# First attention: residual from the scaled rows instead of a stored normalised input

## The diff under test

ScalarE no longer forms `vn` from x. VectorE works out a second factor per row, `(1 + EPS_RMS - EPS_LN / (var + EPS_LN)) ** 0.5`, the inverse of the second norm's scale, and takes the residual as `h * factor + product`, one instruction for each of the four blocks of a group. `h` is kept in three buffers until then, the roots in four instead of two, and the offset is for `h` only. GpSimd's waits follow the new users.

```diff
@@ buffers
-    pin, roots_of = sb("pin", [128, 3, PG]), [sb(f"root{i}", [128, 3, PG]) for i in range(2)]
-    off = [sb(f"off{i}", [128, 2, PG]) for i in range(2)]
+    ve, inv = sb("ve", [128, PG]), sb("inv", [128, PG])
+    pin, roots_of = sb("pin", [128, 3, PG]), [sb(f"root{i}", [128, 3, PG]) for i in range(4)]
+    off = [sb(f"off{i}", [128, PG]) for i in range(2)]
...
-    h = sb("h", [128, PG, C])
+    hs = [sb(f"h{i}", [128, PG, C]) for i in range(3)]
@@ prepare_pool
-        pool.memset(cube[:, :, :], -0.5).then_inc(setup, 1)
+        pool.memset(cube[:, 0, :], 0.5).then_inc(setup, 1)
+        pool.memset(cube[:, 1:3, :], -0.5).then_inc(setup, 1)
@@ ScalarE
             act.wait_ge(*off_ready.now(i))
-            act.wait_ge(*pe_hT.before(i))
+            act.wait_ge(*pe_hT.before(i, turns=3))
+            act.wait_ge(*x2_ready.before(i, turns=3))
             for p in range(PG):
-                act.activation(h[:, p, :], xt(i, p), ACT.Identity, bias=off[i % 2][:, 1, p:p + 1],
-                               scale=roots_of[i % 2][:, 1, p:p + 1]).then_inc(h_ready.sem, 1)
-
-        def head_vn(i):
...
-            for p in range(PG):
-                act.activation(vt(i, p), xt(i, p), ACT.Identity, bias=off[i % 2][:, 0, p:p + 1],
-                               scale=roots_of[i % 2][:, 0, p:p + 1]).then_inc(vn_ready.sem, 1)
+                act.activation(hs[i % 3][:, p, :], xt(i, p), ACT.Identity, bias=off[i % 2][:, p:p + 1],
+                               scale=roots_of[i % 4][:, 1, p:p + 1]).then_inc(h_ready.sem, 1)
...
         def step(g, b, h):
-            head_vn(g + 1)
             head_T(g + 1)
@@ VectorE, head_stats
-            dve.tensor_scalar(pin[:, 1, :], pin[:, 0, :], 1.0 + EPS_RMS, -EPS_LN, ALU.mult, ALU.add).then_inc(in_ready.sem, 1)
+            dve.reciprocal(inv[:, :], ve[:, :]).then_inc(inv_ready.sem, 1)
+            dve.tensor_scalar(pin[:, 1, :], ve[:, :], 1.0 + EPS_RMS, -EPS_LN, ALU.mult, ALU.add).then_inc(in_ready.sem, 1)
+            dve.wait_ge(*inv_ready.now(i))
+            dve.tensor_scalar(pin[:, 0, :], inv[:, :], -EPS_LN, 1.0 + EPS_RMS, ALU.mult, ALU.add).then_inc(in_ready.sem, 1)
@@ VectorE, out_x2
-            dve.wait_ge(*vn_ready.now(i, PG - 1))
-            vg = vn[:, bass.ds(i * PG, PG), :]
-            dve.tensor_tensor(vg, bO0.rearrange("n (p c) -> n p c", p=PG), vg, ALU.add).then_inc(x2_ready.sem, 1)
+            dve.wait_ge(*h_ready.now(i, PG - 1))
+            dve.wait_ge(*root_ready.now(i))
+            for p in range(PG):
+                dve.scalar_tensor_tensor(out=vt(i, p), in0=hs[i % 3][:, p, :], scalar=roots_of[i % 4][:, 0, p:p + 1],
+                                         in1=bO0[:, C * p:C * p + C], op0=ALU.mult, op1=ALU.add).then_inc(x2_ready.sem, 1)
@@ GpSimd, roots
             if runs(g + 2):
-                pool.wait_ge(*in_ready.now(g + 2))
-                pool.wait_ge(*vn_ready.before(g + 2, turns=2))
-                pool.wait_ge(*h_ready.before(g + 2, turns=2))
-                pool.wait_ge(*off_ready.before(g + 2, turns=2))
+                pool.wait_ge(*in_ready.now(g + 2, 1))
+                pool.wait_ge(*h_ready.before(g + 2, turns=4))
+                pool.wait_ge(*off_ready.before(g + 2, turns=4))
+                pool.wait_ge(*x2_ready.before(g + 2, turns=4))
             if runs(g - 2):
                 pool.wait_ge(*ms_ready.now(g - 2))
-                pool.wait_ge(*flat_ready.before(g - 2, turns=2))
-            pool.tensor_tensor(roots_of[g % 2][:, lo:hi, :], pin[:, lo:hi, :], cube[:, lo:hi, :], ALU.pow).then_inc(root_ready.sem, 1)
+                pool.wait_ge(*flat_ready.before(g - 2, turns=4))
+            pool.tensor_tensor(roots_of[(g + 2) % 4][:, lo:hi, :], pin[:, lo:hi, :], cube[:, lo:hi, :], ALU.pow).then_inc(root_ready.sem, 1)
```

More of the change, by code:

```diff
@@ L1545, in attention_parts @@
     T.signals(ctx, nc, "a1t")
-    bn, part, vs_ready, in_ready = sig("bn", PG), sig("part", PG), sig("vs"), sig("in")
+    bn, part, vs_ready, inv_ready, in_ready = sig("bn", PG), sig("part", PG), sig("vs"), sig("inv"), sig("in", 2)
     off_ready = sig("off_ready")
@@ L1551, in attention_parts @@
     rc_ready, y_ready = sig("rc_ready"), sig("y_ready", 2)
-    x2_ready, ms_ready = sig("x2_ready"), sig("ms_ready")
-    dve_signals = [bn, part, vs_ready, in_ready, off_ready, turned, r_ready, mx_ready, s_ready,
+    x2_ready, ms_ready = sig("x2_ready", PG), sig("ms_ready")
+    dve_signals = [bn, part, vs_ready, inv_ready, in_ready, off_ready, turned, r_ready, mx_ready, s_ready,
                    rc_ready, y_ready, x2_ready, ms_ready] + R.dve_signals
@@ L1557, in attention_parts @@
     yT_ready, fT_ready = sig("yT_ready"), sig("fT_ready")
-    vn_ready, h_ready, sq_ready, flat_ready = [sig(n, PG) for n in ("vn_ready", "h_ready", "sq_ready", "flat_ready")]
-    act_signals = [vn_ready, hT_ready, v_ready, pt_ready, q_ready, k_ready, yT_ready, fT_ready,
+    h_ready, sq_ready, flat_ready = [sig(n, PG) for n in ("h_ready", "sq_ready", "flat_ready")]
+    act_signals = [hT_ready, v_ready, pt_ready, q_ready, k_ready, yT_ready, fT_ready,
                    h_ready, sq_ready, flat_ready] + R.act_signals
@@ L1580, in prepare_pool @@
             pool.memset(vs[i][:, :, :, :], 0.0).then_inc(setup, 1)
-        pool.wait_ge(setup, 5)
+        pool.wait_ge(setup, 6)
         for kv in range(KV1):
@@ L1584, in prepare_pool @@
                 pool.memset(vs[i][64 * kv:64 * kv + 64, :, kv, D1:D1 + 1], 1.0).then_inc(setup, 1)
-        pool.wait_ge(setup, 9)
+        pool.wait_ge(setup, 10)
     def prepare_dve(dve):
@@ L1630, in head_T @@
             for p in range(PG):
-                ins = pe.transpose(bT[:, 128 * p:128 * p + 128], h[:, p, :], ident[:, :])
+                ins = pe.transpose(bT[:, 128 * p:128 * p + 128], hs[i % 3][:, p, :], ident[:, :])
             ins.then_inc(pe_hT.sem, 1)
@@ L1770, in head_T @@
                 act.wait_ge(*later)
-                act.wait_ge(setup, 9)
+                act.wait_ge(setup, 10)
             act.wait_ge(*pe_hT.now(i))
@@ L1821, in head_h @@
             act.wait_ge(*off_ready.now(i))
-            act.wait_ge(*pe_hT.before(i))
+            act.wait_ge(*pe_hT.before(i, turns=3))
+            act.wait_ge(*x2_ready.before(i, turns=3))
             for p in range(PG):
-                act.activation(h[:, p, :], xt(i, p), ACT.Identity, bias=off[i % 2][:, 1, p:p + 1],
-                               scale=roots_of[i % 2][:, 1, p:p + 1]).then_inc(h_ready.sem, 1)
-        def head_vn(i):
-            if not runs(i):
-                return
-            act.wait_ge(*off_ready.now(i))
-            for p in range(PG):
-                act.activation(vt(i, p), xt(i, p), ACT.Identity, bias=off[i % 2][:, 0, p:p + 1],
-                               scale=roots_of[i % 2][:, 0, p:p + 1]).then_inc(vn_ready.sem, 1)
+                act.activation(hs[i % 3][:, p, :], xt(i, p), ACT.Identity, bias=off[i % 2][:, p:p + 1],
+                               scale=roots_of[i % 4][:, 1, p:p + 1]).then_inc(h_ready.sem, 1)
         def out_squares(i):
@@ L1838, in out_squares @@
                 return
-            act.wait_ge(*x2_ready.now(i))
+            act.wait_ge(*x2_ready.now(i, PG - 1))
             act.wait_ge(*ms_ready.before(i))
@@ L1852, in out_flat @@
             for p in range(PG):
-                act.activation(flat[b // 2][:, PG * (b % 2) + p, 0:C], vt(i, p), ACT.Copy, scale=roots_of[i % 2][:, 2, p:p + 1]).then_inc(flat_ready.sem, 1)
+                act.activation(flat[b // 2][:, PG * (b % 2) + p, 0:C], vt(i, p), ACT.Copy, scale=roots_of[i % 4][:, 2, p:p + 1]).then_inc(flat_ready.sem, 1)
         def flat_T(i):
@@ L1888, in head_stats @@
                 return
-            norm_stats(dve, lambda p: xt(i, p), st, mv, pin[:, 0, :], bn, part, vs_ready, i, EPS_LN, gate,
+            norm_stats(dve, lambda p: xt(i, p), st, mv, ve, bn, part, vs_ready, i, EPS_LN, gate,
                        [root_ready.before(i), x_ready.now(i, 2)])
             dve.wait_ge(*vs_ready.now(i))
-            dve.tensor_scalar(pin[:, 1, :], pin[:, 0, :], 1.0 + EPS_RMS, -EPS_LN, ALU.mult, ALU.add).then_inc(in_ready.sem, 1)
+            dve.reciprocal(inv[:, :], ve[:, :]).then_inc(inv_ready.sem, 1)
+            dve.tensor_scalar(pin[:, 1, :], ve[:, :], 1.0 + EPS_RMS, -EPS_LN, ALU.mult, ALU.add).then_inc(in_ready.sem, 1)
+            dve.wait_ge(*inv_ready.now(i))
+            dve.tensor_scalar(pin[:, 0, :], inv[:, :], -EPS_LN, 1.0 + EPS_RMS, ALU.mult, ALU.add).then_inc(in_ready.sem, 1)
         def head_off(i):
@@ L1897, in head_off @@
             dve.wait_ge(*root_ready.now(i))
-            dve.wait_ge(*vn_ready.before(i, turns=2))
             dve.wait_ge(*h_ready.before(i, turns=2))
-            m = mv[:, :, 0]
-            dve.scalar_tensor_tensor(out=off[i % 2][:, :, :], in0=bass.AP(m.tensor, m.offset, [m.ap[0], [0, 2], m.ap[1]]), scalar=-1.0,
-                                     in1=roots_of[i % 2][:, 0:2, :], op0=ALU.mult, op1=ALU.mult).then_inc(off_ready.sem, 1)
```

(2 more changed lines are left out.)

## The program it belongs to

```python
def _layernorm(x, axis=-1, eps=1e-05):
    m = jnp.mean(x, axis=axis, keepdims=True)
    v = jnp.var(x, axis=axis, keepdims=True)
    return (x - m) / jnp.sqrt(v + eps)

# layer 2, with v0 = _layernorm(x):
h = _rmsnorm(v0, ln1_w)            # v * rsqrt(mean(v*v) + 1e-6) * w
q, k, v = h @ wq.T, h @ wk.T, h @ wv.T      # rotated, causal softmax, 4 heads of 32
v0 = v0 + y @ wo.T
flat = _rmsnorm(v0, ln2_w)
probs = softmax(flat @ router_w.T)          # top 2 of 8 experts per row
...
x = x + _L0_ffn_ref(_layernorm(x), ...)
```

## Where the time went without the edit

| | before |
|---|---|
| time, median of 3 (us) | 1431.46 |
| lowest and highest (us) | 1427.86, 1432.95 |
| profiled execution: time, span (us) | 1429.35, 1427.3 |
| PE matmul busy (us, share) | 1154.3, 81% |
| VectorE (DVE) busy | 991.3, 69% |
| ScalarE (ACT) busy | 694.0, 49% |
| GpSimd (POOL) busy | 868.2, 61% |
| vn formed by ScalarE: times, median of one (ns), first and last start (us) | 64, 484, 270.6, 495.5 |

### Profiler output for the unedited kernel

One profiled execution on the slowest core, in us unless ns is written; L12 is line 12 of the kernel. 1 busy time (PEld: TensorE's weight loads), 2 busy tenths in 40 slices (PEclk: granted clock), 3 DMA queues, 4 the chain that ended last, 5 costly groups with the idle time before them and its releaser, 6 DMA issues. The chain is left out here.

```text
span 1427.3 us, 33176 instructions
## 1 busy us (share of the span) xinstructions
PE 1154.3 (81%) x9205; PEld 957.5 (67%) x9205; DVE 991.3 (69%) x3903; ACT 694.0 (49%) x1789; POOL 868.2 (61%) x754
## 2 busy tenths in 40 slices
PE   6999999667677741999999993787774199999996
PEld 4776666556676641888888882454543199989995
DVE  4999999978787744577767664878775345565555
ACT  5766666457877831333333331333332145455553
POOL 3567676554477676344444441267777568887887
PEclk9999999899999975999999997777676599999999
DMA  6400000000011112566565673244332245555554
GB/s 186 68 2 2 1 2 2 1 1 24 22 37 41 35 49 79 180 198 199 189 203 192 193 220 108 67 139 121 99 116 63 81 57 72 69 66 67 74 67 46
DMA packets 126253, 122.61 MB, mean 86 GB/s; under 512 B 16576, under 2 KB 108096, under 8 KB 126128
## 3 DMA queue, kind: packets, MB, share of 16 engines
q1 hardware_dynamic: 92720, 85.65, 21.4%
q0 software_dynamic: 32960, 35.36, 12.7%
q10 hardware_dynamic: 448, 0.10, 0.0%
HBM read 76.71 MB, written 44.34 MB: 85 GB/s over the span
## 5 line engine op out<-in xcount | busy, mean ns | idle before, releaser
L2851 POOL DMA_INDIRECT out<-m_yb,m_dsti x142 | 227.5, 1602 | 64.3 <-DVE m_yb L2951 27.4
L2151 POOL DMA_INDIRECT rows<-m_yb,m_dsti x135 | 129.2, 957 | 170.1 <-DVE m_dsti L2282 148.5
L2227 ACT ACTIVATE m_sg<-psum 128x256 f32<-128x256 f32 (+3 forms) x216 | 79.6, 369 | 179.5 <-PE psum L2180 175.5
L1375 POOL DMA_INDIRECT dispatch<-g_flat,g1r_pos x128 | 129.5, 1012 | 51.6 <-issue 32.7
L1117 POOL DMA_INDIRECT dispatch<-common_v,a1r_pos x128 | 125.0, 976 | 52.9 <-issue 35.7
L2180 PE MATMUL psum<-m_xT,m_w 128*128 128x256 f32 (+3 forms) x648 | 140.3, 366 | 0.6 <-ACT m_xT L2218 0.6
L2924 ACT ACTIVATE m_hT<-psum,m_w 128x256 f32<-128x256 f32 (+1 forms) x240 | 92.6, 446 | 98.6 <-PE psum L2878 97.7
L2180 PEld LDWEIGHTS psum<-m_xT,m_w 128*128 128x128 f32 (+1 forms) x648 | 106.2, 178 | 18.3 <-ACT m_xT L2218 1.0
L2889 PE MATMUL psum<-m_w,m_hT 128*128 128x128 f32 x848 | 104.8, 275 | 1.1 <-ACT m_hT L2924 0.6
L2878 PE MATMUL psum<-m_xT,m_w 128*128 128x256 f32 (+1 forms) x480 | 104.0, 360 | 1.0 <-issue 0.8
L2889 PEld LDWEIGHTS psum<-m_w,m_hT 128*128 128x128 f32 x848 | 99.4, 192 | 1.8 <-ACT m_hT L2924 1.6
(11 more groups left out here) (313 smaller groups left out, 3068.7 us busy)
## 6 DMA issues: line engine op xcount, KB each, us to landing
m_w<-in_c_wall SPq DMA_DIRECT2D x54, 533.0 KB
ahead_w<-in_c_wall SPq DMA_DIRECT2D x18, 533.0 KB, 3.5
g1c_y<-rows SPq DMA_DIRECT2D x32, 256.0 KB, 3.4
m_xg<-dispatch SPq DMA_DIRECT2D x47, 132.0 KB
m_xg<-dispatch SPq DMA_DIRECT2D x46, 130.0 KB, 2.2
resident<-in_c_wall SPq DMA_DIRECT2D x8, 578.0 KB, 6.1
out<-x SPq DMA_DIRECT2D x16, 256.0 KB
out<-m_yb,m_dsti POOLq DMA_INDIRECT x142, 3.3
```

Source lines behind the costliest of these rows:

```text
L1375: pool.indirect_dma_start(out=dest, out_offset=bass.IndirectOffsetOnAxis(ap=self.pos[t % 3][:, k, p:p + 1], axis=0), in_=flat[:, p, :], in ...
L2151: pool.indirect_dma_start(out=rows_out, out_offset=bass.IndirectOffsetOnAxis(ap=dsti[j][:, t:t + 1], axis=0), in_=yb[j][:, t, :], in_offse ...
L2227: act.activation(sg[j % 2][0:cn, k, 0:rows], up_banks[j % 2][k][0:cn, 0:rows], ACT.Silu)\
L2851: pool.indirect_dma_start(out=out_rows, out_offset=bass.IndirectOffsetOnAxis(ap=dsti[j][:, t:t + 1], axis=0), in_=yb[j][:, t, :], in_offse ...
```

## Timing with the edit

The edit hardly moved the run time (-0.47%).

| | before | after |
|---|---|---|
| time, median of 11 (us) | 1430.58 | 1421.58 |
| lowest and highest (us) | 1423.31, 1434.62 | 1418.01, 1425.77 |
| profiled execution: span (us) | 1427.3 | 1419.5 |
| ScalarE busy (us) | 694.0 | 672.7 |
| VectorE busy (us) | 991.3 | 997.9 |

The changed kernel is faster: ratio 0.9953, 95% interval 0.9938 to 0.9969, which is 1430.58 x 0.0047 = 6.7 us (4.4 to 8.9). The two medians of the table lie 9.0 us apart, so the size is known to a few microseconds only. In the two traces 564.31 - 558.91 = 5.4 us of the difference are there when the stage's last scatter starts. The other 2.4 us of 7.8 come later, in phases that the diff doesn't touch. There the six traces of this case, all with the same code, take 859.5 to 863.0 us, so these 2.4 us are not shown to come from the change.

What follows compares the result with a forecast made beforehand. ScalarE was taken to carry the first attention's loop. A gain of 0.85 us a pair over six to seven pairs, 5.5 us, less 1 us at the start, saves 4.5 us: 1427 us, between 1421 and 1433.

Steps and rivals of the forecast that it cites:

- What a group can gain: First attention, vn off ScalarE: 1.64 us freed per group, usable about 1.1 us in one group of a pair, 0.5 in the other.
- what GpSimd takes back: First attention: inverse roots queued behind scatters on GpSimd cut the gain per pair of groups from 1.6 to 0.85 us.
- VectorE's bill: Residual as four instructions, 1.1 to 1.4 us for 0.68, plus 0.35 us: about 1.0 us more per group, partly hidden.
- the charge of 1 us at the start: First groups, beside the graph layer's end where VectorE is full: its extra work costs 1 us.
- nearly always busy: Steady part of the first attention: ScalarE, so described, carries the loop of one group, about 14.8 us.
- the root behind ten scatters: Every second group: ten scatters follow a root on GpSimd, so the next root starts some 15 us after the last.
- The strongest way to the other side: Choosing group: VectorE lacks slack, its extra 1 us lengthens each pair by 0.6 us, giving 1437 us; slower had chance 0.14.

## Afterwards

### Why the prediction was right

The direction and the mechanism came out, and about the size: 4.5 us less were forecast and 6.7 us (4.4 to 8.9) measured, and the 1421.58 us of the changed kernel lie in the range of 1421 to 1433 us, near its lower end. That the size came so close is partly luck. What a group can gain and what GpSimd takes back were both put too low, and the two errors nearly cancel; VectorE's bill was put at twice what it is; and the charge of 1 us at the start is not shown. Steps below are counted from the start of one group's squares of the residual to those of the next, for the twelve steps from the first group to the 13th.

**The main cause.** ScalarE stood in the loop of the first attention. In 11 of the 13 groups from 318 us on the finished transposes of h waited 1.07 us in PSUM while it was in the four vn instructions (1.64 us); in the other two PE was late and they waited 0.50 and 0.04 us. Without them the copy of hT starts 0.03 to 0.04 us after PE's last transpose in all 13, and a step that nothing else holds up takes 13.7 or 13.8 us where it took 14.5 or 14.8 us. With the four instructions alone put back, and all else of the change kept, the steps were 14.52 to 14.85 us and the kernel took 0.9993 of the time before (0.9973 to 1.0013). The prediction called ScalarE nearly always busy; that was too strong, as it was busy for 11.51 us of an undisturbed 14.50 us. The loop passes through ScalarE and PE in turn.

**What a group can gain.** The prediction said 1.1 us for one group of a pair and 0.5 us for the other, 1.6 us a pair. The undisturbed steps show 14.84 - 13.84 = 1.00 us for the step without the choice of experts and 14.52 - 13.70 = 0.82 us for the one with it, 1.82 us a pair. The 0.5 us were too low. They were read off the step in which vn starts at 405.00 us and the copy at 406.54 us, where PE ends its transposes at 406.04 us; but PE's granted clock was 0.58 there from 402.3 to 404.2 us, which made PE late. One pair earlier, with the clock at 1.00, PE ends at 390.94 us and the copy starts at 392.01 us: 1.07 us in this kind of group as well.

**What GpSimd takes back.** The prediction said that the root behind ten scatters would cut the gain to 0.85 us a pair, 5.5 us in all. The reason held, and the net size nearly: over twelve steps the changed kernel is 177.22 - 171.37 = 5.85 us shorter, 0.98 us a pair. Against the kernel with vn put back, whose twelve steps had none at a lower clock, it is 4.6 us, 0.77 us a pair. Six undisturbed pairs would be 6 x (13.84 + 13.70) = 165.2 us, so of the 10.7 us that were to be had 6.1 us were given back, 1.0 us a pair where the prediction's numbers make it 1.6 - 0.85 = 0.75 us. (Up to 0.5 us of the 6.1 are PE at a lower clock, in the step that starts at 430.48 us.) From a root to the next with ten scatters between took 14.9 to 15.6 us, as forecast. The kernel before had the same queue of scatters, but it was hidden. There the root behind ten scatters started 406.06 - 405.30 = 0.76 us after the mean squares instead of 0.26 us, and ScalarE still came to the router's rows with no idle time:

```profile
405.13 0.17 DVE L1977 TENSOR_SCALAR a_pin<-a_acc 128x4 f32<-128x4 f32 x1 [0.47 <-ACT common_sq L1844]
...
406.06 2.30 POOL L2024 TENSOR_TENSOR a_root<-a_pin,a_cube 128x12 f32<-128x12 f32 x1
...
408.71 0.68 ACT L1853 ACTIVATE common_v<-vn,a_root 128x128 f32<-128x128 f32 x2
```

In the changed kernel ScalarE's idle time ahead of the router's rows, 0 before, is 11.1 us between 310 and 500 us, of which 8.8 are for the root and 2.2 for a landed scatter. With eight scatters a step instead of six and ten the changed kernel's twelve steps shrank by 3.1 us more (long steps of 15.57 us came to 13.83 us, short ones of 13.70 us to 14.28 us), while those of the kernel before stayed as they were (177.32 against 177.22 us): the limit is one that only the change made visible.

The second form of that limit was not foreseen. The scaled rows go into a buffer that the scatters read, and in one pair ScalarE waited 2.19 us for the last scatter of an earlier batch to land:

```profile
432.46 0.96 POOL L1117 DMA_INDIRECT dispatch<-common_v,a1r_pos  x1 [0.30 <-DVE a_pin L1974]
...
436.63 1.31 ACT L1848 ACTIVATE common_v<-vn,a_root 128x128 f32<-128x128 f32 x4 [2.19 <-DMA dispatch<-common_v,a1r_pos]
```

The root was ready at 435.75; the buffer was not. The scatter issued at 432.46 us counts as landed 3.96 us later, at 436.42 us. That was slow: of the 38 scatters from 380 to 450 us the trace has a landing for 25, a median of 2.3 us after the issue. The Trainium skill, page "DMA: Bandwidth & Descriptors", section "Anatomy of one DMA — SWDGE (gpsimd) path", says that the cost of such a small transfer is nearly all completion, about 2 us; the median of 2.3 us agrees with the size, and the trace doesn't show how it splits.

**VectorE pays, but hidden.** Forecast were 0.28 to 0.34 us for one of the four residual instructions; measured 0.337 us, 1.11 us for the four, against 0.68 us for the old one, as each starts before the one ahead of it has ended. Forecast was about 1.0 us more of VectorE per group in all; measured are about 0.5 us: in steps of the same length its busy time is 12.98 us with vn put back on ScalarE and 12.43 us before, and 11.10 us against 10.65 us in the other step of a pair. Busy time grew and the short steps didn't follow. With the residual as one addition of 0.68 us the kernel took 0.9956 of the time before (0.9928 to 0.9985), no better than the 0.9953 of the changed one, and its twelve steps were 0.9 us shorter. The strongest way to the other side, VectorE full in the group that chooses experts and each pair 0.6 us longer, is ruled out: the step in which it chooses is one of 13.7 us. It wasn't far off, though. VectorE is busy for 12.97 of the 13.70 us of such a step, and its idle time ahead of the mean squares there, from 360 us on, is 0.00 to 0.11 us where it was 0.47 to 0.68 us.

**The 1 us at the start is not shown.** 1 us had been charged to a full VectorE in the first groups, and the first squares do start 1.34 us later in the trace after. But there VectorE waits for PE (2.80 us instead of 1.43 us ahead of its first product with the rotation table), and PE's granted clock differs. Busy time of each engine and the clock, 289.0 to 291.2 and 291.2 to 295.0 us, before and then after:

```profile
core 0: us, PE busy (x) PEld busy (x) DVE busy (x) ACT busy (x) POOL busy (x), PEclk, DMA share, GB/s
...
289.00:291.20 2.20, 1.51 (x6) 0.83 (x7) 1.57 (x5) 0.60 (x1) 2.20 (x2) 1.00 0.00 0
291.20:295.00 3.80, 3.80 (x13) 3.05 (x12) 1.77 (x5) 0.69 (x1) 3.64 (x4) 0.55 0.00 0
```

```profile
core 0: us, PE busy (x) PEld busy (x) DVE busy (x) ACT busy (x) POOL busy (x), PEclk, DMA share, GB/s
...
289.00:291.20 2.20, 1.51 (x5) 1.11 (x6) 1.57 (x5) 0.60 (x1) 2.20 (x2) 0.51 0.00 0
291.20:295.00 3.80, 3.80 (x8) 2.32 (x8) 1.00 (x2) 0.69 (x1) 3.64 (x4) 0.50 0.00 0
```

The same four transposes took 0.66 us before and 1.09 us after, the next matmuls 1.15 and 2.08 us, at the full and at the lower level. The kernel with vn put back shows the lower level there too (0.50), so ScalarE's missing work is not needed for it. Nor does a late start need the change: the kernel before with only its scatters dealt out eight and eight, which is the same code up to its first scatter at 340.29 us, has its first squares at 319.55 us, 3.58 us later than the 315.97 us of the kernel before. Single executions of the same code differ there by more than the 1.34 us, so no run shows a cost of VectorE at the start, and none rules out a small one.

### What to carry to other kernels

An instruction whose result nobody on the critical path needs yet still costs time if it stands, on an in-order engine, ahead of one that somebody does need; what it costs is the gap between "input ready" and "start" of the instruction behind it, not its own length (here 1.07 us of 1.64 us). When a loop gets shorter, add up what the other engines issue between two of their own loop-carried results: GpSimd's root with ten scatters needed about 15 us, which cost nobody anything with steps of 14.8 us and made ScalarE wait when the steps were to be 13.8 us. Dealing the scatters out evenly gave 3.1 us of that back over twelve steps. A releaser in a wait list is a guess: check it against the earlier step's times before believing that removing it frees the waiter.

### What the runs showed of the hardware

A single stretch at the lower clock lengthens a step of this loop by more than the change shortens one. In the kernel before, one step took 15.82 us instead of 14.5, with the granted clock down to 0.53 in it (busy time and clock by stretch of that step, then the undisturbed step behind it):

```profile
435.90:441.00 5.10, 4.48 (x39) 4.26 (x40) 4.83 (x17) 3.09 (x11) 2.97 (x3) 1.00 0.05 16
441.00:446.00 5.00, 4.05 (x52) 3.46 (x50) 3.42 (x15) 4.07 (x11) 3.82 (x4) 0.88 0.17 54
446.00:452.00 6.00, 5.11 (x23) 4.64 (x22) 3.14 (x7) 4.82 (x18) 3.21 (x2) 0.53 0.07 23
452.00:466.50 14.50, 10.54 (x102) 9.52 (x102) 11.73 (x45) 11.51 (x33) 10.77 (x12) 1.00 0.15 48
```

Eight score matmuls that take 1.05 us at the full clock took 1.91 us there, twice, on the path between the copy of k and the hT copy: 1.7 us together, of which 1.3 us show in the step. Stretches that lie wholly at one level read 0.50 or 0.51 and 1.00 in these traces, that is 1.2 and 2.4 GHz; 0.88 and 0.53 above are means over longer stretches. The Trainium skill, page "TensorE: Matmul & The Clock Gate", Part 1, says the same two levels and that how many matmuls fall on the lower one varies from run to run of one kernel. The traces agree on the levels. On the variation, the mean granted clock of the kernel before was 0.900 to 0.908 over the 23 executions timed beside the experiments, and in the one execution traced of each kernel such a step of 15.82 us stands at another place with the scatters dealt out eight and eight, and in none of the twelve with vn put back. For a reader this means: compare step lengths of undisturbed steps, since the sum over twelve (5.85 us against 4.6 us here) carries 1.3 us of such a stretch.
